# A conv-attention-mixture block: router sums from raw tokens, one-pass normalisation, earlier gate, plain fp32 first products

## The chip, the cores and the metric

The kernel runs on one core of one Trainium2 chip. A core has five engines that run their own instruction streams and wait for each other on semaphores: TensorE (PE; its weight loads appear as PEld), VectorE (DVE), ScalarE (ACT), GpSimd (POOL) and SyncE (SP), which here only issues transfers. The metric is the device time of one launch in microseconds (us); lower is better.

## What is computed

Four images of 64 channels and 16 x 16 points go through two layers. The first is attention over the 256 points of each image, its output gated by a number per image. The second is attention and a mixture of experts over the same points as tokens. A router picks two of eight experts per image, from the mean of the normalised tokens.

```python
feat = mean(x, (2, 3)) + max(x, (2, 3))
complexity = sigmoid(w_ce2 @ silu(w_ce1 @ feat))         # one number per image
x = x + wproj @ attention(x) * complexity
t = tokens(x)                                            # 4 x 256 x 64
t = t + attention(ln(t))
z = ln(t)                                                # (t - mean) * rstd, over the 64 channels
logits = mean(z, over the 256 tokens) @ Wr + br          # 4 x 8
w = softmax(logits); w = softmax(w * min(1, capacity / loads)); two experts with the largest w
h = gelu(z @ W1[e] + b1[e]);  y = h @ W2[e] + b2[e]      # for the two chosen experts
t = t + ln(w0 * y0 + w1 * y1 + z) * gamma + beta
```

## The kernel before

All of it is one hand-written program; the order on each engine is the order in which the code stands. Images are handled in two pairs (p = 0, 1), since two images of 64 channels fill the 128 partitions, and tokens in two halves (h) of 128.

*First layer.* Scores go to PSUM, VectorE takes each row's maximum (`row_max`, L494), ScalarE the exponentials (`exponentials`, L364), TensorE transposes the probabilities (L839), ScalarE copies them (`keep_probsT`, L369), TensorE multiplies them with the values (`attend`, L848). The gate's numbers come from a small product over `feat` (L912), an exponential on ScalarE (`hid_e`, L403), three steps on VectorE (L579, L581, L583), a product (`cpx_ps`, L923), an exponential (`cpx_e`, L407), and a write on VectorE (L589) into the last column of the values, so every `attend` waits for it (`gate_kept`). At the same time GpSimd splits all first expert weights into a high part and a low rest of a shorter format, fp32r (L295, L297), so that the first products can be made of two fp32r passes.

*Second layer.* VectorE forms the new tokens (`residual`) and their moments `mv`, ScalarE the inverse deviation `rstd` (L377). The tokens are centred (`cent`) and then multiplied by `rstd` (`z`), for the first pair of the second normalisation on GpSimd (L301, L309), for the second pair on VectorE (L538, L548). The router's sums (`sum_tokens`, L876) are products of `cent` with `rstd`; VectorE masks them (`zsum`, L645), a product with `wr` gives the logits (L962), then come maximum, exponential (L434), its inverse (`r_inv`, L654), a product for the loads, its inverse (`load_inv`, L659), the top two, and a register load of their numbers on three engines (`chosen`, L253). GpSimd adds beta to the tokens (`tokb`, L317).

*Experts.* z is split into high and low parts too (`zparts`), transposed per image (`transpose_parts`, L887) and copied (`keep_zpT`, L389). The chosen first weights are copied into place (`gather_first`, L260 and L446), the biases too (L264). `hidden` (L981) multiplies, once per image; ScalarE applies Gelu. Meanwhile VectorE forms the mixing weights (L677 to L697), ScalarE their tanh (L449), TensorE broadcasts them (L1009), and `mix` (L992) multiplies the hidden values with scaled second weights. `keep_warm` (L817) issues products whose result nobody reads, in counts given by the `WARM_` constants.

## Time and profile before

| | us |
|---|---|
| median of three runs | 51.45 (51.22 to 51.9) |
| profiled execution | 51.35 |
| its span from first to last instruction | 49.3 |
| TensorE / VectorE / ScalarE / GpSimd busy | 41.4 / 32.3 / 29.4 / 13.4 |
| mean granted clock of TensorE | 0.934 |

The profile is of one execution. The 2 us between its own time and its span lie outside the program's instructions. Busy shares are means over stages with different limits; what sets the end is read from the chain of waits and the timeline. Starts are counted from the beginning of the span, and a line such as L494 is a line of the kernel.

### The profile page before, as it was taken

To read this page: it belongs to the slowest core of one execution; us is meant where nothing else is said; L and a number is where in the kernel's file an instruction comes from. 1 tells how busy PE (TensorE), PEld (TensorE's weight loads), DVE (VectorE), ACT (ScalarE), POOL (GpSimd) and SP (SyncE) were. 2 spreads that over 40 slices of the span, in tenths; PEclk is the share of its full clock that TensorE was granted. 3 is DMA by queue.
4 is the path that set the end of the run, shared out by engine and by line. 5 is a ranking of instruction groups with operands and counts; after the bars stand their busy time and mean duration, and the time that the engine had idled before them with its cause. 6 is when DMAs were issued, how large, how long until landed. Compare 5 with 4: busy or idle time off the path is not lost.

```text
span 49.3 us, 957 instructions
## 1 busy us (share of the span) xinstructions
PE 41.4 (84%) x278; PEld 32.0 (65%) x280; DVE 32.3 (66%) x158; ACT 29.4 (60%) x82; POOL 13.4 (27%) x34
## 2 busy tenths in 40 slices
PE   3999999987999599989989999899768999994000
PEld 1337567867999196667769985657167988992000
DVE  1107047994778996492783899966496939689900
ACT  0905526989444336089299526189989996477300
POOL 5400016992004000000000095920480700034600
PEclk9999999999999999999999999999999999855555
DMA  0599792000000000000000000000000000000122
GB/s 0 108 371 338 202 366 90 0 0 0 0 0 13 0 0 7 0 0 0 0 0 0 0 0 0 0 13 0 7 0 0 0 0 0 0 0 0 53 66 101
DMA packets 1301, 2.14 MB, mean 43 GB/s; under 512 B 144, under 2 KB 656, under 8 KB 1296
## 3 DMA queue, kind: packets, MB, share of 16 engines
q1 hardware_dynamic: 1152, 1.82, 11.0%
q10 hardware_dynamic: 144, 0.26, 2.0%
q8 instruction: 2, 0.03, 0.2%
q14 instruction: 3, 0.02, 0.2%
HBM read 1.82 MB, written 0.26 MB: 42 GB/s over the span
## 4 chain that ended last, share of the span: by engine, by line
PE 56%; DVE 23%; ACT 6%; issue 6%; DVEq 2%
PE bankA L848 11%; PE bankA L817 7%; PE bankA L824 7%; DVE neg_max L494 6%; PE bankB L992 6%; PE bankB L839 5%; ACT probs L364 5%; PE bankA L981 5%; PE bankB L904 3%; PE bankB L817 2%; DVE stats L510 2%; DVE tok L529 2%; PE bankB L998 2%; DVEq L253 2%; DVE outs L775 1%
## 5 line engine op out<-in xcount | busy, mean ns | idle before, releaser
L364 ACT ACTIVATE probs<-bankA,neg_max 128x256 f32<-128x256 f32 x16 | 6.6, 473 | 3.6 <-DVE neg_max L494 3.6
L848 PE MATMUL bankA<-vals,probsT 128*128 128x65 f32 x64 | 8.1, 275 | 0.5 <-DVE vals L589 0.5
L848 PEld LDWEIGHTS bankA<-vals,probsT 128*128 128x128 f32 x64 | 7.7, 191 | 0.8 <-DVE vals L589 0.7
L494 DVE TENSOR_REDUCE neg_max<-bankA 128x2 f32<-128x512 f32 x8 | 5.2, 682 | 2.9 <-PE bankA L824 2.9
L369 ACT ACTIVATE probsT<-bankB 128x512 f32<-128x512 f32 x8 | 4.8, 603 | 2.1 <-PE bankB L839 2.0
L817 PE MATMUL bankA<-const-bfloat16-1.0 128*128 128x512 bf16 x15 | 5.0, 478 | 0.8 <-PEq L1064 0.8
L301 POOL TENSOR_TENSOR cent<-tok,mv 128x256 f32<-128x256 f32 x2 | 1.2, 614 | 16.3 <-DVE mv L517 16.3
L839 PE MATMUL bankB<-ident,probs 128*128 128x128 f32 x32 | 5.0, 280 | 0.4 <-ACT probs L364 0.2
L839 PEld LDWEIGHTS bankB<-ident,probs 128*128 128x128 f32 x32 | 3.5, 146 | 1.1 <-ACT probs L364 0.7
L992 PE MATMUL bankB<-w2s,hact 128*128 128x64 f32 x28 | 4.2, 304 | 0.0
L992 PEld LDWEIGHTS bankB<-w2s,hact 128*128 128x128 f32 x28 | 3.8, 214 | 0.2
L817 PEld LDWEIGHTS bankA<-const-bfloat16-1.0 128*128 128x128 bf16 x15 | 1.5, 112 | 2.5 <-issue 1.9
L454 ACT ACTIVATE hact<-bankA,b1s 128x256 f32<-128x256 f32 x8 | 3.1, 475 | 0.0
L981 PE MATMUL bankA<-zpT,w1s 128*128 128x256 f32 x16 | 2.4, 290 | 0.9 <-DVE w1s L260 0.7
L521 DVE RECIPROCAL rsum<-bankA 128x2 f32<-128x2 f32 x8 | 1.3, 168 | 2.5 <-PE bankA L848 2.2
L517 DVE BATCH_NORM_AGGREGATE mv<-stats 128x2 f32<-128x6 f32 x22 | 2.9, 168 | 0.0
L981 PEld LDWEIGHTS bankA<-zpT,w1s 128*128 128x128 f32 x16 | 2.0, 189 | 1.4 <-ACT zpT L389 1.2
L510 DVE BATCH_NORM_STATS2 stats<-tok 128x6 f32<-128x64 f32 x16 | 2.8, 214 | 0.0
L817 PE MATMUL bankB<-const-bfloat16-1.0 128*128 128x512 bf16 (+1 forms) x11 | 2.5, 354 | 0.1
L297 POOL TENSOR_TENSOR w1r<-w,w1r 128x1024 fp32r<-128x1024 f32 x1 | 2.4, 2353 | 0.1
L824 PE MATMUL bankA<-keys,x 64*128 64x256 f32 x16 | 2.3, 402 | 0.0
L340 POOL TENSOR_TENSOR gammas<-scaled,l 128x128 f32<-128x128 f32 x2 | 0.9, 431 | 5.3 <-ACT scaled L473 5.3
(142 smaller groups left out, 84.4 us busy)
## 6 DMA issues: line engine op xcount, KB each, us to landing
w<-in_w SPq DMA_DIRECT2D x1, 512.0 KB, 5.7
gx<-in_gx SPq DMA_DIRECT2D x1, 352.0 KB, 3.3
l<-in_l SPq DMA_DIRECT2D x1, 329.0 KB, 4.9
w2b<-in_w SPq DMA_DIRECT2D x1, 260.0 KB, 5.9
x<-in_x ACTq DMA_DIRECT2D x1, 256.0 KB, 2.8
out<-outs SPq DMA_DIRECT2D x2, 64.0 KB, 1.7
out<-outs SPq DMA_DIRECT2D x1, 128.0 KB, 2.0
l<-in_l SPq DMA_DIRECT2D x1, 64.0 KB, 2.6
```

What stands on the lines that cost most here:

```text
L364: nc.scalar.activation(probs[:, l, b, h], scores(b)[:, h], ACT.Exp, bias=neg_max[:, l, b, h:h + 1]).then_inc(probs_done, 1)
L369: nc.scalar.activation(probsT[:, l, b].rearrange("q k n -> q (k n)"), bankB[b][:, :], ACT.Copy).then_inc(pT_kept, 1)
L454: nc.scalar.activation(hact[:, b, k], bankA[b][:, k * N:(k + 1) * N], ACT.Gelu, bias=b1s[:, b, k:k + 1]).then_inc(h_done, 1)
L494: nc.vector.tensor_reduce(neg_max[:, l, b], scores(b), AX_X, ALU.max, negate=True).then_inc(max_done, 1)
L510: nc.vector.bn_stats(stats[:, l, b // PAIR, h, b % PAIR], src[:, h]).then_inc(stats_done, 1)
L517: nc.vector.bn_aggr(mv[:, l, p, PAIR * h + i], stats[:, l, p, h, i]).then_inc(mv_done, 1)
L817: nc.tensor.matmul(bank[:, 0:width], ones.to_broadcast([P, P]), ones.to_broadcast([P, width]), start=True, stop=True)
L824: mm = nc.tensor.matmul(scores(b)[:, h], q[:, h * P:(h + 1) * P], keys[rows_of, l, p], start=True, stop=True)
L839: mm = nc.tensor.transpose(bankB[b][:, kh * N + h * P:kh * N + (h + 1) * P], probs[:, l, b, h, kh * P:(kh + 1) * P], ident[:, :])
L848: mm = nc.tensor.matmul(attn(b)[:, h], probsT[:, l, b, kh, h * P:(h + 1) * P], vals[:, l, p, i, kh], start=kh == 0, stop=kh == HALVES - 1)
L981: mm = nc.tensor.matmul(bankA[b][:, k * N:(k + 1) * N], w1s[:, b, k, part], zpT[:, b], start=part == 0, stop=part == 1)
L992: mm = nc.tensor.matmul(mixed_half(b, h), hact[:, b, k, h * P:(h + 1) * P], w2s[:, b, k, :], start=k == 0 and (h == 0 or b >= PAIR), stop= ...
```

## The change

The gate's small steps stand earlier on VectorE, ScalarE and TensorE. The centred tokens go: (t - mean) * rstd is one operation with two scalars per partition, four of them per pair, each over 64 columns. `sum_tokens` multiplies the raw tokens with `rstd`; what the missing mean would add is taken out of the router's weights, from which their own mean over the channels is subtracted (a product with the constant `per_c`, L913 after, and an operation on VectorE, L601 after). The split into high and low parts goes, for weights and tokens: z is transposed once per pair (`transpose_normalised`) and the first products take plain fp32 over 64 rows per image (`hidden`, now once per pair). Weight copies are half as wide and dealt out differently, and the counts of `keep_warm` change.

On VectorE in the first layer, before (neg_max is a row maximum, hid the gate's three steps, the vals from cpx_e the gate's write):

```order
L494 TENSOR_REDUCE neg_max<-bankA 128x2 [waits score_ready] x2
L579 TENSOR_SCALAR hid<-hid_e 32x4 [waits hide_done]
L581 RECIPROCAL hid_s<-hid 32x4 [waits gate_step]
L583 TENSOR_TENSOR hid<-bankB,hid_s 32x4 [waits gate_step]
L494 TENSOR_REDUCE neg_max<-bankA 128x2 [waits score_ready]
L499 COPY vals<-bankB 128x2x2x64 [waits val_ready]
L494 TENSOR_REDUCE neg_max<-bankA 128x2 [waits score_ready]
L589 TENSOR_SCALAR vals<-cpx_e 128x2x2x2 [waits cpxe_done]
L499 COPY vals<-bankB 128x2x2x64 [waits val_ready]
```

and after:

```order
L463 TENSOR_REDUCE neg_max<-bankA 128x2 [waits score_ready]
L539 TENSOR_SCALAR hid<-hid_e 32x4 [waits hide_done]
L541 RECIPROCAL hid_s<-hid 32x4 [waits gate_step]
L543 TENSOR_TENSOR hid<-bankB,hid_s 32x4 [waits gate_step]
L463 TENSOR_REDUCE neg_max<-bankA 128x2 [waits score_ready]
L547 TENSOR_SCALAR vals<-cpx_e 128x2x2x2 [waits cpxe_done]
L468 COPY vals<-bankB 128x2x2x64 [waits val_ready]
L463 TENSOR_REDUCE neg_max<-bankA 128x2 [waits score_ready] x2
L468 COPY vals<-bankB 128x2x2x64 [waits val_ready]
```

The three steps stand behind the first maximum instead of the second, and the gate's write ahead of the values' first copy.

On VectorE at the router, before (cent and z are the second pair's tokens, zsum the masked sums):

```order
L538 TENSOR_TENSOR cent<-tok,mv 128x256 [waits mv_done]
L548 TENSOR_TENSOR z<-cent,rstd 128x256 [waits rstd_done,cent_done]
L645 TENSOR_TENSOR zsum<-own_half,bankA 128x2 [waits half_done,zsum_ready] x2
L649 TENSOR_REDUCE r_nmax<-bankA 4x1 [waits lg_ready]
L651 TENSOR_TENSOR zparts<-z,zparts 128x4x64 [waits high_done]
L654 RECIPROCAL r_inv<-r_sum 4x1 [waits rexp_done]
L656 TENSOR_SCALAR rw<-r_exp,r_inv 4x8 [waits rt_step]
L659 RECIPROCAL load_inv<-bankA 4x8 [waits load_ready]
```

and after:

```order
L601 SCALAR_TENSOR_TENSOR wr<-l,bankB 128x8 [waits wrm_ready]
L606 TENSOR_TENSOR zsum<-own_half,bankA 128x2 [waits half_done,zsum_ready] x2
L510 TENSOR_SCALAR z<-tok,mv,rstd 128x64 [waits rstd_done]
L510 TENSOR_SCALAR z<-tok,mv,rstd 128x64 x3
L611 TENSOR_REDUCE r_nmax<-bankA 4x1 [waits lg_ready]
L613 COPY ztT<-bankB 128x256 [waits ztT_ready]
L615 RECIPROCAL r_inv<-r_sum 4x1 [waits rexp_done]
L617 TENSOR_SCALAR rw<-r_exp,r_inv 4x8 [waits rt_step]
L620 RECIPROCAL load_inv<-bankA 4x8 [waits load_ready]
```

The normalising of the second pair now stands behind the masked sums, and a copy of the transposed pair (ztT) behind the logits' maximum.

On GpSimd, from the first layer to the register load of the chosen numbers, before:

```order
L293 TENSOR_SCALAR wr<-l 128x8 [waits l1_in]
L295 CAST w1r<-w 128x8x128 [waits w1_in]
L297 TENSOR_TENSOR w1r<-w,w1r 128x8x128 [waits w1_split]
L301 TENSOR_TENSOR cent<-tok,mv 128x256 [waits mv_done] x2
L309 TENSOR_TENSOR z<-cent,rstd 128x256 [waits rstd_done,cent_pool]
L312 TENSOR_TENSOR zparts<-z,zparts 128x4x64 [waits high_done]
L317 TENSOR_TENSOR tokb<-tok,l 128x256 [waits tok_done] x2
L253 TENSOR_LOAD top_id [waits top_done]
```

and after:

```order
L294 TENSOR_SCALAR z<-tok,mv,rstd 128x64 [waits rstd_done]
L294 TENSOR_SCALAR z<-tok,mv,rstd 128x64 x3
L301 TENSOR_TENSOR tokb<-tok,l 128x256 [waits tok_done,zsum_kept]
L301 TENSOR_TENSOR tokb<-tok,l 128x256 [waits tok_done]
L250 TENSOR_LOAD top_id [waits w1_in,w2_in,top_done]
```

The weight operations and the centring are gone; the bias additions (tokb) now wait for the masked sums.

The core of the diff (the semaphores' names and the loss of the split's buffers are left out):

```diff
-WARM_START, WARM_KEYS, WARM_TOKENS, WARM_NORM, WARM_LOGITS, WARM_ROUTING = 6, 4, 2, 7, 3, 6
+WARM_START, WARM_KEYS, WARM_TOKENS, WARM_NORM, WARM_LOGITS, WARM_ROUTING = 6, 4, 2, 7, 3, 9
+WARM_HIDDEN, WARM_MIX = 3, 1
...
# GpSimd
+            pool.memset(per_c[:, :], -1.0 / (C * N)).then_inc(consts_done, 1)
...
-            pool.tensor_copy(w1r[:, :, 0], w1[:, :, :]).then_inc(w1_split, 1)
-            pool.wait_ge(w1_split, 1)
-            pool.tensor_tensor(w1r[:, :, 1], w1[:, :, :], w1r[:, :, 0].bitcast(F32), ALU.subtract).then_inc(w1_split, 1)
...
+            for h in range(HALVES):
+                for i in range(PAIR):
+                    at = PAIR * h + i
+                    done = pool.tensor_scalar(z[:, 1, 0, h, i], tok[:, 1, 0, h, i], mv[:, 1, 0, at, 0:1],
+                                              rstd[:, 1, 0, at:at + 1], ALU.subtract, ALU.mult)
+            done.then_inc(z_pool, 1)
+            pool.wait_ge(zsum_kept, PAIRS)
...
+            for b in (1, 3):
+                ids[b] = chosen(mybir.EngineType.Pool, b)
+                for k, e in enumerate(ids[b]):
+                    gather_first(pool, b, k, e, w1_pool)
+                for k, e in enumerate(ids[b]):
+                    gather_bias(pool, b, k, e, b1_pool)
# ScalarE
-            exponentials(0, 0)
             act.wait_ge(hid_ready, 1)
             nc.scalar.activation(hid_e[:, :], hid_ps, ACT.Exp, scale=-1.0).then_inc(hide_done, 1)
+            exponentials(0, 0)
+            act.wait_ge(cpxu_ready, 1)
+            nc.scalar.activation(cpx_e[:, :], cpx_ps, ACT.Exp, scale=-1.0).then_inc(cpxe_done, 1)
             exponentials(0, 1)
...
             inverse_deviation(1, 0)
-            high_part(0)
             inverse_deviation(1, 1)
-            high_part(1)
+            act.wait_ge(ztT_ready, 1)
+            nc.scalar.activation(ztT[:, 0], zT_ps(0), ACT.Copy).then_inc(ztT_act, 1)
...
+            for k, e in enumerate(chosen(mybir.EngineType.Activation, 2)):
+                nc.scalar.activation(w1s[:, 2, k:k + 1], w1[:, bass.ds(e, 1)], ACT.Copy).then_inc(w1_act, 1)
# VectorE
             def normalise(l, p):
...
+                for h in range(HALVES):
+                    for i in range(PAIR):
+                        at = PAIR * h + i
+                        nc.vector.tensor_scalar(z[:, l, p, h, i], tok[:, l, p, h, i], mv[:, l, p, at, 0:1],
+                                                rstd[:, l, p, at:at + 1], ALU.subtract, ALU.mult).then_inc(z_done, 1)
...
+            for k, e in enumerate(ids[0]):
+                gather_first(nc.vector, 0, k, e, w1_dve)
             dve.wait_ge(stanh_done, 1)
             nc.vector.tensor_scalar(s_den[:, :], s_tanh[:, :], 1.0, None, ALU.add).then_inc(wt_step, 1)
-            gather_first(nc.vector, 0, 0, ids[0][0], w1_dve)
# TensorE
+            pe.wait_ge(hid_done, 1)
+            nc.tensor.matmul(cpx_ps, gx[0:HID, GX["wce2"]], hid[:, :], start=True, stop=True).then_inc(cpxu_ready, 1)
             values(0, 0, x, mvp[:, :])
...
+            pe.wait_ge(consts_done, 4)
+            nc.tensor.matmul(wrm_ps, per_c[:, :], l1[0:C, L1["wr"]], start=True, stop=True).then_inc(wrm_ready, 1)
             keep_warm(bankB[0], WARM_NORM)
             sum_tokens(0)
             sum_tokens(1)
...
+            transpose_normalised(0)
+            transpose_normalised(1)
             keep_warm(bankA[0], WARM_LOGITS)
-            transpose_parts(0)
...
+                    for i in range(PAIR):
+                        b, rows = PAIR * p + i, slice(C * i, C * (i + 1))
+                        mm = nc.tensor.matmul(bankA[b][:, k * N:(k + 1) * N], w1s[rows, b, k], ztT[rows, p],
+                                              start=True, stop=True)
                 mm.then_inc(h_ready, 1)
...
             hidden(0)
-            hidden(1)
-            pe.wait_ge(zpT_kept, B)
+            keep_warm(bankB[1], WARM_HIDDEN)
             pe.wait_ge(widiag_done, 1)
             pe.wait_ge(tanh_done, 1)
             nc.tensor.matmul(wi_ps.rearrange("q b w k -> q (b w k)"), ones4[0:B, :],
...
-            hidden(2)
-            hidden(3)
+            hidden(1)
+            keep_warm(bankB[1], WARM_MIX)
             mix(0)
```

## Rows read from the trace of the kernel before

**Rows 1.** Chain of waits at the first gate: start, length, what.
```profile
10.76 0.62 DVE vals L589
...
11.43 1.11 PE bankA L848 x8
```

**Rows 2.** Timeline, 7 to 11.4: start, length, engine, line, operation, count, [idle before].
```profile
7.04 0.69 DVE L494 TENSOR_REDUCE neg_max<-bankA 128x2 f32<-128x512 f32 x1 [0.56 <-PE bankA L824]
...
8.23 0.71 PE L830 MATMUL bankB<-mvp,x 128*128 128x128 f32 x4
...
8.67 0.25 DVE L579 TENSOR_SCALAR hid<-hid_e 32x4 f32<-32x4 f32 x1 [0.34 <-ACT hid_e L403]
...
8.78 0.60 PE L839 MATMUL bankB<-ident,probs 128*128 128x128 f32 x4
...
8.99 2.35 POOL L297 TENSOR_TENSOR w1r<-w,w1r 128x1024 fp32r<-128x1024 f32 x1
...
9.36 0.38 PE L923 MATMUL bankB<-hid,gx 32*128 32x4 f32 x2
9.67 0.71 PE L830 MATMUL bankB<-mvp,x 128*128 128x128 f32 x4
...
9.83 0.40 DVE L499 COPY vals<-bankB 128x256 f32<-128x256 f32 x1
...
9.97 0.84 ACT L364 ACTIVATE probs<-bankA,neg_max 128x256 f32<-128x256 f32 x2
```

**Rows 3.** Timeline, 30.4 to 33.6: the second normalisation and the router.
```profile
30.43 0.65 DVE L538 TENSOR_TENSOR cent<-tok,mv 128x256 f32<-128x256 f32 x1
...
30.66 0.20 ACT L377 ACTIVATE rstd<-lnv 128x4 f32<-128x4 f32 x1
...
30.75 0.82 POOL L317 TENSOR_TENSOR tokb<-tok,l 128x256 f32<-128x256 f32 x1
...
31.11 0.75 DVE L548 TENSOR_TENSOR z<-cent,rstd 128x256 f32<-128x256 f32 x1
31.13 0.52 PEld L876 LDWEIGHTS bankA<-rstd,cent 128*128 128x128 f32 x4 [0.15 <-DVE cent L538]
31.78 0.21 DVE L645 TENSOR_TENSOR zsum<-own_half,bankA 128x2 f32<-128x2 f32 x2
32.47 0.26 ACT L434 ACTIVATE r_exp<-bankA,r_nmax 4x8 f32<-4x8 f32 x1 [0.16 <-DVE r_nmax L649]
32.84 0.38 PE L887 MATMUL bankB<-ident,zparts 128*128 128x128 f32 x2
...
32.85 0.15 DVE L654 RECIPROCAL r_inv<-r_sum 4x1 f32<-4x1 f32 x1
33.38 0.20 DVE L659 RECIPROCAL load_inv<-bankA 4x8 f32<-4x8 f32 x1
```

**Rows 4.** Timeline, 35.1 to 39.9: weight copies, tanh, hidden and mixing products.
```profile
35.16 0.16 DVE L677 TENSOR_SCALAR s_den<-s_tanh 4x8 f32<-4x8 f32 x1 [0.89 <-ACT s_tanh L439]
35.20 0.40 POOL L260 CAST w1s<-w1r 128x256 fp32r x1 [2.85 <-DVE top_id L667]
35.30 0.45 DVE L260 CAST w1s<-w1r 128x256 fp32r x1
36.69 0.30 ACT L449 ACTIVATE wi_diag<-s_diff,s_inv 4x8 f32<-4x8 f32 x1
...
37.80 1.20 PE L981 MATMUL bankA<-zpT,w1s 128*128 128x256 f32 x8 [0.15 <-issue]
38.84 1.06 PE L992 MATMUL bankB<-w2s,hact 128*128 128x64 f32 x8
```

**Rows 5.** A pair's scores; then stretches: length, TensorE busy (count), granted clock, DMA.
```profile
5.88 1.14 PE L824 MATMUL bankA<-keys,x 64*128 64x256 f32 x8
...
41.90:42.75 0.85, 0.85 (x9) 1.00 0.00 0
42.75:44.85 2.10, 2.10 (x11) 0.50 0.00 0
```

More of the change, by code:

```diff
@@ L203, in build @@
         aT_ps, mvp_ps = bankA[0][:, 0:C], bankB[3][:, 0:C]
+        wrm_ps = bankB[2][:, 16:16 + E]
         hid_ps, cpx_ps = bankB[2][0:HID, 0:B], bankB[2][:, 8:8 + B]
@@ L319, in _ @@
             pool.wait_ge(top_done, 1)
-            ids = {1: chosen(mybir.EngineType.Pool, 1)}
             pool.wait_ge(w2_in, 16)
-            pool.wait_ge(w1_split, 2)
-            gather_first(pool, 1, 0, ids[1][0], w1_pool)
-            for k, e in enumerate(ids[1]):
-                gather_bias(pool, 1, k, e, b1_pool)
-            second, = chosen(mybir.EngineType.Pool, 2, first=1)
-            gather_first(pool, 2, 1, second, w1_pool)
-            ids[3] = chosen(mybir.EngineType.Pool, 3)
-            for k, e in enumerate(ids[3]):
-                gather_bias(pool, 3, k, e, b1_pool)
+            pool.wait_ge(w1_in, 16)
+            ids = {}
+            for b in (1, 3):
[4 more added lines that the diff above has]
+                    gather_bias(pool, b, k, e, b1_pool)
             pool.wait_ge(wi_kept, 1)
@@ L436, in _ @@
             nc.scalar.preload_act_table(ACT.Gelu)
-            keep_zpT(0)
             act.wait_ge(topn_done, 1)
             nc.scalar.activation(s_tanh[:, :], top[:, :], ACT.Tanh, scale=-0.5, bias=top_half[:, :]).then_inc(stanh_done, 1)
-            for b in range(1, B):
-                keep_zpT(b)
             act.wait_ge(top_done, 1)
-            act.wait_ge(w1_split, 2)
-            for b, first in ((1, 1), (3, 0)):
-                for k, e in enumerate(chosen(mybir.EngineType.Activation, b, first), start=first):
-                    nc.scalar.activation(w1s[:, b, k:k + 1], w1r[:, :, :, :].bitcast(F32)[:, bass.ds(e, 1)],
-                                         ACT.Copy).then_inc(w1_act, 1)
+            act.wait_ge(w1_in, 16)
+            for k, e in enumerate(chosen(mybir.EngineType.Activation, 2)):
+                nc.scalar.activation(w1s[:, 2, k:k + 1], w1[:, bass.ds(e, 1)], ACT.Copy).then_inc(w1_act, 1)
             act.wait_ge(sw_done, 2)
@@ L921, in _ @@
             transpose_probs(0, 0)
-            pe.wait_ge(hid_done, 1)
-            nc.tensor.matmul(cpx_ps, gx[0:HID, GX["wce2"]], hid[:, :], start=True, stop=True).then_inc(cpxu_ready, 1)
             values(0, 1, x, mvp[:, :])
@@ L967, in _, with hidden @@
                              stop=True).then_inc(load_ready, 1)
-            for b in range(1, B):
-                transpose_parts(b)
             keep_warm(bankA[0], WARM_ROUTING)
-            def hidden(b):
-                pe.wait_ge(zpT_kept, b + 1)
-                for done, count in ((w1_dve, (2, 2, 3, 3)), (w1_pool, (0, 1, 2, 2)), (w1_act, (0, 1, 1, 3))):
-                    if count[b]:
-                        pe.wait_ge(done, count[b])
-                for k in range(K):
-                    for part in range(2):
-                        mm = nc.tensor.matmul(bankA[b][:, k * N:(k + 1) * N], w1s[:, b, k, part], zpT[:, b],
-                                              start=part == 0, stop=part == 1)
+            def hidden(p):
+                if p == 0:
+                    pe.wait_ge(ztT_act, 1)
+                else:
+                    pe.wait_ge(ztT_dve, 1)
+                for k in range(K):
+                    if p == 0:
+                        pe.wait_ge(w1_dve, k + 1)
+                    else:
+                        pe.wait_ge(w1_act, k + 1)
+                    pe.wait_ge(w1_pool, K * p + k + 1)
+                    for i in range(PAIR):
+                        b, rows = PAIR * p + i, slice(C * i, C * (i + 1))
+                        mm = nc.tensor.matmul(bankA[b][:, k * N:(k + 1) * N], w1s[rows, b, k], ztT[rows, p],
+                                              start=True, stop=True)
                 mm.then_inc(h_ready, 1)
```

121 lines of the change are left out of this document (39 added, 82 removed).

## The prediction

> **What bounds the kernel now.** I read the chain of waits first, since it names the work that ended last at each moment, then the timeline around the two places where the change moves work, and the granted clock by stretch. All times are microseconds of the profiled execution (51.35 in all, against a median of 51.45).
>
> The chain lies on TensorE for most of the span; I stay with three stretches.
>
> *The gate of the first layer.* The first attention product starts at 11.43, released by VectorE's write of the gate (L589) [rows 1]. That write covers 8 numbers per partition and still lasts from 10.76 to 11.38. GpSimd's split of the first weights (L297) runs from 8.99 to 11.34, and the write ends 0.04 behind it [rows 2]. So what is late here is not the gate's chain but GpSimd's 2.35 operation, which VectorE's small operation could not pass.
>
> *The router.* VectorE centres and normalises the second pair of images at 30.43 to 31.08 and 31.11 to 31.86. TensorE's second token sum starts at 31.13, behind the first of these; then come the logits, the exponential (32.47), its inverse (32.85) and the loads' inverse (33.38) [rows 3]. VectorE and GpSimd take turns here: GpSimd's bias addition of 30.75 lasts 0.82 and ends (31.57) 0.49 after the centring, and the normalising, issued at 31.11, ends 0.29 after that addition.
>
> *The experts.* The second half of the hidden products starts at 37.80, mixing starts at 38.84, and it keeps TensorE occupied to 44.85 [rows 4, 5]. The granted clock is 1.00 (2.4 GHz) up to 42.75 and 0.50 (1.2 GHz) from there, while mixing goes on [rows 5].
>
> **The change, part by part.**
>
> *Split gone, gate early: -0.84.* The sigmoid's three small steps now follow the first row maximum (7.04 + 0.69 = 7.73). From the first step's start to the gate's product is 9.36 - 8.67 = 0.69 today, of which 0.1 may be waiting for GpSimd; I take 0.59, so the product starts at about 8.3, behind all scores, and holds TensorE for 9.67 - 9.36 = 0.31. From 8.61 TensorE has two value blocks and two groups of four transposes, at 8.78 - 8.23 = 0.55 and 0.45 each (four transposes take 0.60 to their last end, and the next product can follow after three quarters of it) [rows 2]: 2.0 in all, so the first attention product can start at 10.6. The gate's exponential and write then lie at 8.7 to 9.2, since nothing of GpSimd is in their way. Gain 11.43 - 10.59 = 0.84. The cover is thin: ScalarE's exponentials take 0.84 per image [rows 2], and the second image's now start 0.4 later, behind a later row maximum; where they become the bound, 0.5 is left. Between -0.9 and -0.5.
>
> *Normalising in one pass, first layer: 0.* Four 64-column operations replace a centring and a 256-column product. Without GpSimd 256 columns stream in 0.29 (the turns above), so I put one of the four at 0.12. TensorE may begin after two of them, and it is itself occupied until then. Bounds: -0.1 to +0.1.
>
> *Token sums from raw tokens: +0.03.* The second sum no longer waits for the centring (31.08) but for the deviation (30.66 + 0.20 = 30.86) [rows 3]. That would give 0.25. But a product for the weights' mean now stands ahead of the warm-up products and both sums; the gate's product, the nearest row, holds TensorE 0.31, and only 0.15 was idle ahead of the second sum. So the sum starts at about 31.2; as the normalising no longer stands ahead of the masked sums (31.78), the logits start within 0.03 of before. Between -0.2 and +0.2.
>
> *Router behind the logits: +0.75.* Two things are put ahead of it. ScalarE now copies the transposed first pair before the exponential: transposes (0.38) and copy come to 0.42 behind the 32.47 of today. VectorE normalises the second pair between the masked sums and the logits' maximum; TensorE transposes it (0.38, as the pair at 32.84), VectorE copies it (0.40, as the values at 9.83), and only then comes the inverse of 32.85 [rows 2, 3]. Started at 31.95, four operations of 0.12 end at 32.45, and the inverse comes 0.8 behind that, at 33.27: +0.42, level with ScalarE's path. But the same masked sums release GpSimd's two bias additions, 0.49 each when they have their turn. By the turns in [rows 3] an addition gets between two of VectorE's four; each one that does so adds 0.3 to 0.5. I take one: +0.75. With none +0.42, with both +1.3.
>
> Here the Trainium skill speaks against the change. Its page "SBUF — State Buffer", section "SBUF: two separate sides", says that VectorE and GpSimd share a port pair as an exclusive lock, held for a whole instruction by whoever starts first, and that a VectorE operation with two inputs in SBUF or in a two-port mode needs it. The rows of the gate and of the router agree: VectorE's operation ended 0.04 and 0.29 behind GpSimd's. By that rule every one of four short operations can lose its turn, and both additions get in; if the two engines only shared bandwidth, neither would.
>
> *From the loads' inverse to mixing: +0.2.* Before, mixing starts 38.84 - 33.38 = 5.46 behind it. In the new order both weight copies stand ahead of the weights' step (L677, 35.16, 1.78 behind the inverse). The first copy takes 0.45 today, waiting for GpSimd's 0.40 [rows 4]; two of half the width, each with a GpSimd copy to pass, I put at 0.75. Between that step and the tanh's end (36.99) lie 1.83, from which the two copies go, 0.35 where they are not hidden by waits: the tanh ends 4.0 behind the inverse instead of 3.61. Before, TensorE was still in the hidden products by then; now it waits for the tanh, then does the weights' broadcast (0.31), the second hidden block (below) and one warm-up product (0.2): mixing at 5.65. Bounds 0 and +0.45.
>
> *First products in plain fp32 over 64 rows: 0.* Four products of 64 rows x 256 columns, counted in eight passes, hold TensorE as the scores of a pair do: 1.14 to the last end, against 38.84 - 37.80 = 1.04 from start to start for the old block [rows 4, 5]. The new one covers two images as the old eight passes did. If the passes didn't run in pairs, as those of the scores do, each block would cost up to 0.7 more.
>
> *Sum:* -0.84 + 0.03 + 0.75 + 0.2 = +0.14, where the 0.03 is inside the 0.75 already: +0.1. 51.35 + 0.1 = 51.45, and I say 51.4.
>
> **The rivals.**
> 1. *Both additions get between VectorE's four.* For it: the strict turns of [rows 3]. Against: the additions wait for a semaphore first, and the four may be through. The inverse comes 1.3 late instead of 0.75: 51.35 + 0.65 = 52.0; with the upper bound of the tail 52.3. It is slower than before from the point where the second addition starts before VectorE's fourth operation. The page's lock rule gives this rival's time.
> 2. *None gets between.* Router +0.42: 51.35 - 0.84 + 0.42 + 0.2 = 51.1, with the lower bounds of sums and tail 50.7.
> 3. *The clock's fall moves.* From 42.75 on the last products take about twice as long: the stretches show 9 products in 0.85 and 11 in 2.10 [rows 5]. If the fall stays at its time of the span, a shift of mixing counts almost double (52.5 for rival 1, 50.8 for rival 2); a fall behind the last product gives 0.9 back (50.5). For it: the run's own spread, 51.22 to 51.9. Against: nothing shows which way.
> 4. *The products aren't paired:* +0.9, 52.3. Against: the scores' rows have the same shape.
>
> **How the numbers follow.** Forecast (one addition in between) 0.45; rival 1 0.22; rival 2 0.21; rival 3 0.08, half each way; rival 4 0.04. The range 50.5 to 52.5 runs from rival 2 with a kind clock to rival 1 with an unkind one. A measurement can tell about 2% from no change, that is 50.4 and 52.5: faster 0.12 (rival 2 with its lower bounds and the clock), slower 0.14 (rivals 1 and 4 with theirs), within 0.74.
>
> **What would show it.** The gate's write should take under 0.25 and the first attention product start near 10.6; if it starts past 11, ScalarE is the bound. The second token sum should start 0.84 before 31.2; the first half's copy on ScalarE should end right ahead of the exponential; among VectorE's four normalising operations one should last about 0.5 beside a bias addition. The tanh should end 4.0 behind the loads' inverse, with TensorE waiting for it. I am wrong if GpSimd's additions don't delay VectorE, or if the granted clock falls elsewhere among the mixing products.

## The result, and the profile after

| | us |
|---|---|
| before, on the same chip | 51.77 median of 6 (51.22 to 52.14) |
| after | 53.93 median of 6 (53.12 to 54.78) |
| after to before | 1.0295 (95% interval 1.0229 to 1.0361): slower, about 1.5 us |

Four of ten executions of the changed kernel took 54.6 to 54.8, the first profiled one among them; this ratio and those further on leave out such long executions of any kernel, so that a ratio need not be that of the medians, and the rows below are of a second profiled execution, of 53.14 (span 50.95), unless something else is said.

The two profiles, cut where the same step stands in both. Each cut is the start of a named operation; the mixing starts with the first product of `mix`.

| stretch | before | after | difference | predicted |
|---|---|---|---|---|
| start to first row maximum | 7.04 | 7.12 | +0.08 | 0 |
| to the first attention product | 4.39 | 3.50 | -0.89 | -0.84 |
| to the second layer's first scores | 7.79 | 8.75 | +0.96 | 0 |
| to the loads' inverse | 14.16 | 15.82 | +1.66 | +0.75 |
| to mixing | 5.46 | 5.66 | +0.20 | +0.2 |
| to the end of the span | 10.42 | 10.11 | -0.31 | 0 |
| sum | 49.26 | 50.95 | +1.69 | +0.1 |

Two rows of this table are far off the forecast: the first layer's normalising and the router.

*The gate*, on the timeline (start, length, engine, line, operation, count, [idle before]); it answers to [rows 1, 2]:

```profile
7.12 0.69 DVE L463 TENSOR_REDUCE neg_max<-bankA 128x2 f32<-128x512 f32 x1 [0.56 <-PE bankA L782]
...
9.00 0.17 DVE L547 TENSOR_SCALAR vals<-cpx_e 128x8 f32<-128x8 f32 x1
...
10.61 0.85 PE L806 MATMUL bankA<-vals,probsT 128*128 128x65 f32 x6
```

The write that lasted 0.61 before takes 0.17, and attention starts 3.49 behind the first maximum instead of 4.39.

*The first layer's normalising*, the chain of waits (start, length, what, count), from the normalising of the first pair to the second layer's first scores:

```profile
15.05 0.90 DVE z L510 x4
...
15.99 0.34 PE bankB L813
...
18.15 0.90 DVE z L510 x4
...
19.43 1.07 PE bankA L782 x8
```

In the kernel before, the chain stays on TensorE from the first layer's attention products through the first pair's transposes:

```profile
14.26 1.79 PE bankA L848 x16
...
16.11 0.38 PE bankB L817
16.49 0.23 PE bankB L855 x2
```

So VectorE's four 64-column operations, which I had put beside TensorE's work, now hold TensorE up, twice 0.90.

*The router*, timeline; it answers to [rows 3]:

```profile
32.11 0.16 DVE L606 TENSOR_TENSOR zsum<-own_half,bankA 128x2 f32<-128x2 f32 x1 [0.29 <-PE bankA L834]
32.19 1.68 DVE L510 TENSOR_SCALAR z<-tok,mv,rstd 128x64 f32<-128x64 f32 x4
...
32.35 1.24 POOL L301 TENSOR_TENSOR tokb<-tok,l 128x256 f32<-128x256 f32 x2 [1.22 <-DVE zsum L606]
...
33.79 0.15 DVE L611 TENSOR_REDUCE r_nmax<-bankA 4x1 f32<-4x8 f32 x1
...
33.97 0.26 ACT L408 ACTIVATE r_exp<-bankA,r_nmax 4x8 f32<-4x8 f32 x1 [0.66 <-DVE r_nmax L611]
...
35.17 0.20 DVE L620 RECIPROCAL load_inv<-bankA 4x8 f32<-4x8 f32 x1
```

and the four operations alone (shortest, median and longest, ns):

```profile
L510 DVE TENSOR_SCALAR z<-tok,mv,rstd x4: 304/472/679, 32.2 to 33.6; 128x64 f32<-128x64 f32 x4
```

Both bias additions run inside the 1.68 of the four: two of the four last over 0.6, two 0.3. The logits were done by 32.52 (L921, 32.32 + 0.20), and VectorE came to their maximum at 33.79.

*From the loads' inverse to mixing*, timeline; it answers to [rows 4]:

```profile
35.07 2.14 PE L775 MATMUL bankA<-const-bfloat16-1.0 128*128 128x512 bf16 x9
...
37.40 1.14 PE L944 MATMUL bankA<-ztT,w1s 64*128 64x256 f32 x8 [0.19 <-DVE w1s L257]
...
38.47 0.83 PE L775 MATMUL bankB<-const-bfloat16-1.0 128*128 128x512 bf16 x3
...
38.59 0.30 ACT L418 ACTIVATE wi_diag<-s_diff,s_inv 4x8 f32<-4x8 f32 x1 [1.11 <-DVE s_inv L654]
...
39.23 0.39 PE L971 MATMUL bankB<-wi_diag,ones 4*128 4x16 f32 x2
39.55 1.13 PE L944 MATMUL bankA<-ztT,w1s 64*128 64x256 f32 x8
```

Mixing starts at 40.84. The hidden blocks in plain fp32 take 1.13 to 1.14, as a pair's scores do [rows 5]. All of mixing runs at a granted clock of 1.00 (2.4 GHz) here (columns: length, busy time and count of PE, PEld, DVE, ACT, POOL, then granted clock, DMA share, GB/s), where before it fell in its middle [rows 5]:

```profile
40.84:45.85 5.01, 5.01 (x38) 4.50 (x38) 3.69 (x21) 4.10 (x11) 0.30 (x2) 1.00 0.00 0
```

So mixing takes 5.01 where it took 6.01 (38.84 to 44.85). Next to nothing of this reaches the end. VectorE's last output operations, before and after:

```profile
46.03 0.86 DVE L775 SCALAR_TENSOR_TENSOR outs<-gam,rstd,tokb 128x64 f32<-128x64 f32 x3
...
47.95 0.86 DVE L733 SCALAR_TENSOR_TENSOR outs<-gam,rstd,tokb 128x64 f32<-128x64 f32 x3
```

They end 8.05 behind the first mixing product before and 7.97 after. So 0.08 of the 0.31 in the last row of the table lies ahead of that end; the other 0.23 lies behind it, where only the last output transfer is left (2.37 before, 2.14 after). The run with the wide first layer (below) has the clock at 1.00 through all of mixing as well, and its last stretch is 10.38, as long as before. The 0.31 is therefore not the clock's. Where the fall lies goes by the execution: in the one of 54.68 it lies 3.0 behind the first mixing product, and there VectorE's last output ends 8.73 behind it.

### The profile page after: what moved, and what is told of

The parts are those of the page before. It is cut to its first block, busy times and chain, and to the rows that moved or that the text cites. A ratio compares the mean times of both kernels' runs of the same rounds, so it can differ in the third digit from the quotient of the medians.

```text
span 52.5 us, 959 instructions
## 1 busy us (share of the span) xinstructions
PE 44.5 (85%) x282; PEld 32.5 (62%) x285; DVE 32.6 (62%) x165; ACT 27.6 (53%) x76; POOL 9.3 (18%) x34
## 2 busy tenths in 40 slices
DMA packets 1301, 2.14 MB, mean 41 GB/s; under 512 B 144, under 2 KB 656, under 8 KB 1296
## 4 chain that ended last, share of the span: by engine, by line
PE 73%; DVE 14%; ACT 4%; issue 2%; DVEq 1%
PE bankA L775 13%; PE bankA L806 10%; PE bankB L955 9%; PE bankA L782 8%; PE bankB L797 7%; DVE z L510 7%; PE bankB L775 5%; PE bankA L944 4%; ACT probs L346 3%; DVE neg_max L463 3%; PE bankB L861 2%; PE bankB L788 2%; PE bankA L955 2%; PE bankB L961 2%; PE bankA L834 2%
## 5 line engine op out<-in xcount | busy, mean ns | idle before, releaser
L775 PE MATMUL bankA<-const-bfloat16-1.0 128*128 128x512 bf16 x18 | 7.3, 569 | 0.8 <-PEq L1026 0.8
L294 POOL TENSOR_SCALAR z<-tok,mv,rstd 128x64 f32<-128x64 f32 x4 | 2.3, 583 | 26.2 <-ACT rstd L359 26.2
L955 PE MATMUL bankB<-w2s,hact 128*128 128x64 f32 x28 | 4.9, 339 | 0.2 <-issue 0.2
L955 PEld LDWEIGHTS bankB<-w2s,hact 128*128 128x128 f32 x28 | 4.6, 250 | 0.2
L775 PEld LDWEIGHTS bankA<-const-bfloat16-1.0 128*128 128x128 bf16 x18 | 2.2, 132 | 4.0 <-issue 3.8
L510 DVE TENSOR_SCALAR z<-tok,mv,rstd 128x64 f32<-128x64 f32 x12 | 3.6, 368 | 0.0
L775 PE MATMUL bankB<-const-bfloat16-1.0 128*128 128x512 bf16 (+1 forms) x14 | 3.1, 336 | 0.2 <-issue 0.2
L782 PE MATMUL bankA<-keys,qrys 64*128 64x256 f32 x16 | 2.3, 402 | 0.0
L944 PE MATMUL bankA<-ztT,w1s 64*128 64x256 f32 x16 | 2.3, 402 | 0.0
L775 PEld LDWEIGHTS bankB<-const-bfloat16-1.0 128*128 128x128 bf16 x17 | 1.4, 101 | 1.5 <-issue 0.7
```

Source lines behind the costliest of these rows:

```text
L510: nc.vector.tensor_scalar(z[:, l, p, h, i], tok[:, l, p, h, i], mv[:, l, p, at, 0:1], rstd[:, l, p, at:at + 1], ALU.subtract, ALU.mult).th ...
L775: nc.tensor.matmul(bank[:, 0:width], ones.to_broadcast([P, P]), ones.to_broadcast([P, width]), start=True, stop=True)
L782: mm = nc.tensor.matmul(scores(b)[:, h], q[:, h * P:(h + 1) * P], keys[rows_of, l, p], start=True, stop=True)
L944: mm = nc.tensor.matmul(bankA[b][:, k * N:(k + 1) * N], w1s[rows, b, k], ztT[rows, p], start=True, stop=True)
L955: mm = nc.tensor.matmul(mixed_half(b, h), hact[:, b, k, h * P:(h + 1) * P], w2s[:, b, k, :], start=k == 0 and (h == 0 or b >= PAIR), stop= ...
```

## The experiments

Theory after the result: three things cost time, the 64-column operations of the first layer (+0.96), GpSimd's two additions between VectorE's four (rival 1), and what stands ahead of the router's softmax. Its rivals: the clock among the warm-up products, and the plain fp32 products.

### What the changed kernel loses

**The additions behind VectorE's four.**

```diff
-            pool.wait_ge(zsum_kept, PAIRS)
+            pool.wait_ge(z_done, HALVES * PAIR * (PAIRS + 1))
```

> The changed kernel, with GpSimd's two bias additions released by the end of VectorE's four normalising operations instead of by the masked sums. Theory 'turns' (the additions get between VectorE's four): the four shrink from 1.61 to 0.9 (4 x 0.22), the router's exponential and all behind it come 0.6 to 0.7 earlier, and the total falls by 0.6 to 0.7, by more if TensorE's clock then stays up. Rival 'width' (four short operations are slow by themselves): the four stay above 1.4 and the total moves by less than 0.2.

Measured: 52.00 (51.86 to 52.47); ratio to before 1.0058 (0.9981 to 1.0135). Timeline:

```profile
31.60 0.98 DVE L510 TENSOR_SCALAR z<-tok,mv,rstd 128x64 f32<-128x64 f32 x4
...
32.66 1.23 POOL L301 TENSOR_TENSOR tokb<-tok,l 128x256 f32<-128x256 f32 x2 [2.12 <-DVE z L510]
...
33.88 0.20 DVE L620 RECIPROCAL load_inv<-bankA 4x8 f32<-4x8 f32 x1
```

The same four operations take 0.98 instead of 1.68, and the inverse comes 15.11 behind the second layer's first scores (18.77) instead of 15.82. The additions cost 0.70, where the prediction's terms for rival 1 and rival 2 differ by 0.88 (1.3 - 0.42); 0.95 of the router's +1.66 is something else. The time fell by more than that, from about 53.2 to 52.0: the other 0.58 between the two profiles lies ahead of the first row maximum (6.54 against 7.12), which the edit does not touch.

**The second pair's normalising ahead of the masked sums** (the additions then come behind it too).

```diff
+            normalise(1, 1)
             for p in range(PAIRS):
                 dve.wait_ge(zsum_ready, p + 1)
...
-            normalise(1, 1)
             dve.wait_ge(lg_ready, 1)
```

> The changed kernel, with the second pair normalised ahead of the masked sums (where the kernel before had it). Theory 'place': VectorE idles from 30.03 to 31.56 there, so the four operations fit ahead of the sums, the logits' maximum comes at about 32.1 instead of 33.23, and the total falls by 1.0 to 1.2, by more if the clock stays up in the router. Rival 'turns alone': what costs is the meeting with GpSimd and not the place, so this gives no more than the run that only delays the additions (0.6 to 0.7).

Measured: 52.48 median (51.5 to 52.7), too far apart for a ratio; its trace tells more. Timeline:

```profile
31.58 0.98 DVE L510 TENSOR_SCALAR z<-tok,mv,rstd 128x64 f32<-128x64 f32 x4 [0.46 <-ACT rstd L359]
...
33.09 0.15 DVE L611 TENSOR_REDUCE r_nmax<-bankA 4x1 f32<-4x8 f32 x1 [0.29 <-PE bankA L921]
...
33.45 0.38 ACT L405 ACTIVATE ztT<-bankB 128x256 f32<-128x256 f32 x1 [1.91 <-PE bankB L844]
...
33.73 0.24 ACT L408 ACTIVATE r_exp<-bankA,r_nmax 4x8 f32<-4x8 f32 x1
...
34.54 0.20 DVE L620 RECIPROCAL load_inv<-bankA 4x8 f32<-4x8 f32 x1
```

Here the four stand beside TensorE's sums, and the maximum waits for the logits again. The inverse comes 14.66 behind the first scores (19.88): another 0.45 back, 0.50 left against before. Both steps together are 1.16, within the 1.0 to 1.2 that the first expectation gave to the place. The exponential now waits for ScalarE's copy.

**Six warm-up products instead of nine** ahead of the hidden products (`WARM_ROUTING`).

```diff
-WARM_START, WARM_KEYS, WARM_TOKENS, WARM_NORM, WARM_LOGITS, WARM_ROUTING = 6, 4, 2, 7, 3, 9
+WARM_START, WARM_KEYS, WARM_TOKENS, WARM_NORM, WARM_LOGITS, WARM_ROUTING = 6, 4, 2, 7, 3, 6
```

> The changed kernel with 6 instead of 9 warm-up products ahead of the hidden products. Theory 'own products': at the low clock the nine last to 38.18 although the weights are there at 36.98, so with six the hidden products start about 1.2 earlier where the clock is low, and 0 to 0.2 earlier where it is full; the total falls by 0.6 or more. Rival 'tanh': TensorE waits for the tanh (38.34) before the second hidden block anyway, so the total falls by at most 0.9 in the low-clock executions and by nothing in the others.

Measured: 53.14 median (52.64 to 53.65), ratio 1.0171 (1.0075 to 1.0267). Its profile has the inverse 15.82 behind the scores and mixing 5.66 behind the inverse, both as with nine. At the upper clock the three products more cost nothing. What sets its span below that of the changed kernel (50.45 against 50.95) lies ahead of the first row maximum, 6.60 against 7.12, and that differs between executions of one kernel. Why two of its runs were about a microsecond longer than the other two stays open; there is no profile of one.

**The first layer's normalising as before**, on the changed kernel: centring on GpSimd for the first pair, on VectorE ahead of the queries for the second, then one product of 256 columns.

```diff
-            normalise(0, 0)
+            normalise_wide(0)
...
-            normalise(0, 1)
+            centre_second()
...
+            normalise_wide(1)
```

> The changed kernel with the first layer's normalisation as it was before (256 columns wide, centring apart: on GpSimd for the first pair, on VectorE ahead of the queries for the second). Theory 'width': the four operations of 0.22 cost 0.9 where the old one cost 0.42, twice, and hold TensorE; the second layer's scores start about 0.8 earlier than 18.88 and the total falls by 0.6 to 0.9. Rival 'cover': TensorE is occupied there anyway, and less than 0.3 comes back.

Measured: 52.69 median (51.84 to 53.74), ratio 1.0017 (0.9923 to 1.0112). Two of its executions took 51.84 and 51.90, the other two 53.47 and 53.74; why stays open. VectorE is off the chain of waits again:

```profile
14.79 0.38 PE bankB L793
15.17 0.25 PE bankB L831 x2
...
17.99 1.06 PE bankA L800 x7
```

From the first attention product (10.07) to the second layer's scores (17.92) are 7.85 instead of 8.75: all but 0.06 of the 0.96 comes back. VectorE's own rows say why. The four narrow operations take 0.97 and stand in the path; the wide product takes 0.42, as in the kernel before (0.42 at 15.74, 0.41 at 18.38), and the centring was done beside other work (on VectorE at 16.34, 0.43):

```profile
14.49 0.42 DVE L526 TENSOR_TENSOR z<-cent,rstd 128x256 f32<-128x256 f32 x1
```

The run restores the width and the separate centring together, so it does not tell the two apart. That 64 columns take more than a quarter of the 0.42 could be seen in the trace of the kernel before, at an operation beside which GpSimd is idle (timeline):

```profile
39.56 0.23 DVE L710 TENSOR_SCALAR w2s<-w2b,wk 128x64 f32 x1
```

**All three together** (wide first layer, second pair's normalising early, six warm-up products).

> The changed kernel with three of its steps undone or mended together: the first layer's normalisation as before (centring, then one product of 256 columns), the second pair's normalisation of the second layer ahead of the masked token sums (so that GpSimd's additions come behind it), six warm-up products instead of nine ahead of the hidden products. If the loss was first layer +0.9, additions in between +0.7 to +1.1 and the clock's fall beside nine warm-up products, what is left is gate -0.88, router +0.5, tail +0.2: -0.2 against before, ratio 0.996 (0.990 to 1.003). If the loss lies in the plain fp32 products or elsewhere behind the logits, it stays above 1.015.

Measured: 51.22 (50.99 to 51.77), ratio 0.9947 (0.9906 to 0.9987). The stretches of its profile: gate -0.89, first layer +0.06, router 14.65 (+0.49), tail 5.67 (+0.2), together -0.14 or 0.997. So the loss is accounted for, and plain fp32 has no part in it.

**The copies behind the router's steps**, on top of that: ScalarE's copy of the transposed pair behind the exponential, VectorE's behind the choice of experts.

```diff
-            act.wait_ge(ztT_ready, 1)
-            nc.scalar.activation(ztT[:, 0], zT_ps(0), ACT.Copy).then_inc(ztT_act, 1)
...
             nc.scalar.preload_act_table(ACT.Gelu)
+            act.wait_ge(ztT_ready, 1)
+            nc.scalar.activation(ztT[:, 0], zT_ps(0), ACT.Copy).then_inc(ztT_act, 1)
```

> The kernel of the last run (first layer's normalisation as before, the second pair's normalisation ahead of the masked sums, six warm-up products), with the two copies of the transposed tokens moved behind the router's steps: ScalarE's behind the exponential and its table load, VectorE's behind the choice of experts. If the +0.5 left between the second layer's scores and the loads' inverse is ScalarE's copy ahead of the exponential (the exponential started 0.3 behind it, 0.49 behind the logits' maximum), the inverse comes 0.4 to 0.5 earlier and the whole is 0.3 to 0.5 shorter: ratio 0.986 to 0.989 against before. If TensorE's transposes behind the logits are what count, nothing changes (0.995). If the copies now hold back the weights' copies and the hidden products, it is slower than that.

Measured: 51.22 (50.93 to 51.46), ratio 0.9887 (0.9819 to 0.9956). The chain of waits:

```profile
31.72 0.59 PE bankB L861 x4
32.30 0.65 PE bankA L792 x3
32.96 0.14 PE bankA L943 x2
```

The exponential starts 0.19 behind the maximum instead of 0.65, but the inverse is only 0.09 earlier (14.56): behind the logits TensorE does the transposes and three warm-up products, and the loads' product waits for those. By the inverse the second of the three expectations held. The ratio is one that the first expectation names, but its interval reaches 0.9956, and the stretches of the profile account for 0.09 only.

**The loads' product ahead of the transposes**, on top of that.

```diff
-            transpose_normalised(0)
-            transpose_normalised(1)
             keep_warm(bankA[0], WARM_LOGITS)
             pe.wait_ge(rt_step, 1)
             nc.tensor.matmul(load_ps, r_inv[:, :].to_broadcast([B, B]), r_exp[:, :], start=True,
                              stop=True).then_inc(load_ready, 1)
+            transpose_normalised(0)
+            transpose_normalised(1)
             keep_warm(bankA[0], WARM_ROUTING)
```

> The run with the copies behind the router's steps, with TensorE's order changed as well: behind the logits first the three warm-up products, then the loads' product, and only then the two pairs' transposes. In that run the loads' product starts 0.41 behind the end of the softmax's inverse, 0.75 behind the first of the three warm-up products, which follow the transposes. If TensorE's queue (transposes, then warm-up products) is what is left of the router's loss, the product starts within 0.15 of the inverse's end, the loads' inverse comes about 14.2 behind the second layer's first scores (before: 14.16; without this edit 14.56), and the whole is 0.3 to 0.4 shorter than without it: 0.980 to 0.985 against before. If VectorE's steps (the product's wait for the two steps behind the inverse) are what holds it, it stays at 14.5 and the ratio at 0.987 to 0.990. If the transposes, now later, hold back the copies and the first hidden products, the gain shows up to the loads' inverse and is lost ahead of mixing (more than 5.7 from one to the other).

Measured: 50.60 (50.45 to 51.00), ratio 0.9836 (0.9766 to 0.9905). Timeline:

```profile
31.58 0.15 DVE L630 RECIPROCAL r_inv<-r_sum 4x1 f32<-4x1 f32 x1 [0.42 <-ACT r_exp L409]
...
31.78 0.19 PE L941 MATMUL bankA<-r_exp,r_inv 4*4 4x8 f32 x2
...
32.02 0.20 DVE L635 RECIPROCAL load_inv<-bankA 4x8 f32<-4x8 f32 x1
```

The product follows the inverse at once, the loads' inverse comes 14.21 behind the scores (before 14.16), and mixing 5.66 behind it. With this the router's +1.66 is divided: additions 0.70, normalising behind the masked sums 0.45, copies and TensorE's queue 0.45 (0.09 and 0.35), in the order in which the edits were made. The last 0.05 stays open.

### The granted clock among the warm-up products

**The changed kernel once more.**

> The changed kernel once more, unaltered, for a second profile of it. The execution profiled first was one of the longer ones; in it mixing starts 7.0 behind the loads' inverse, while the granted clock is at its lower level from 34.4 to 37.8 and nine warm-up products at 0.43 each stand ahead of the hidden products. If that stretch is what makes an execution of this kernel long, one of 53.1 to 53.3 shows no lower clock between 33 and 40 and mixing 5.65 behind the inverse, with the loss before the inverse (1.66 from the second layer's first scores) unaltered. If the nine products are the bound at full clock too, mixing stays at 6 or more behind the inverse.

Measured: 53.52 median (53.14 to 54.67), ratio 1.035 (1.027 to 1.0429). This is the execution shown above: no lower clock ahead of mixing, which starts 5.66 behind the inverse. In the execution of 54.68 (same columns as above):

```profile
31.60:34.42 2.82, 1.66 (x13) 0.79 (x11) 2.32 (x9) 1.37 (x4) 1.24 (x2) 1.00 0.03 6
34.42:37.84 3.42, 3.42 (x11) 1.24 (x11) 2.14 (x17) 1.45 (x4) 1.23 (x6) 0.50 0.01 2
```

and its timeline on TensorE:

```profile
33.37 0.44 PE L844 MATMUL bankB<-ident,z 128*128 128x128 f32 x2 [1.03 <-DVE z L510]
...
34.51 3.74 PE L775 MATMUL bankA<-const-bfloat16-1.0 128*128 128x512 bf16 x9
```

There the clock fell to 0.50 (1.2 GHz) after TensorE had stood idle for 1.03, waiting for the second pair; the nine products took 3.74 instead of 2.14 and became the bound, and mixing started 7.0 behind the inverse. That is 1.34 of the 1.55 by which this span is longer than the other one; behind the first mixing product it lost 0.77 more, and ahead of the first row maximum it was 0.56 shorter. It comes on top of the loss and does not explain it.

The idle time alone does not decide on the fall. In the execution of 53.14 TensorE stands idle as long at the same place, and its clock stays at 1.00:

```profile
33.92 0.44 PE L844 MATMUL bankB<-ident,z 128*128 128x128 f32 x2 [1.03 <-DVE z L510]
```

**Warm-up products put into that idle time.**

```diff
             transpose_normalised(0)
-            transpose_normalised(1)
             keep_warm(bankA[0], WARM_LOGITS)
+            transpose_normalised(1)
```

> The changed kernel with the three warm-up products of the logits put between the two pairs' transposes, so that TensorE works while it waits for VectorE's normalising of the second pair (about 1 us of idle time before). If that idle time is what lets the granted clock fall among the nine warm-up products, the longer executions vanish: all runs at 53.0 to 53.3. If the fall's place goes by something earlier, both groups stay (53.2 and 54.6).

Measured: 53.14 (52.73 to 53.52), ratio 1.0251 (1.0176 to 1.0325). None of the four executions is near 54.6. With four in ten for the changed kernel, four without one can be chance. That the idle time lets the clock fall is not shown; what else it takes stays open.

### What the gate's gain is due to

Three edits of the kernel before: the gate's steps in the new order with the split left where it is; the split held back until the gate is written; both.

```diff
             pool.wait_ge(w1_in, 16)
+            pool.wait_ge(gate_kept, 1)
             pool.tensor_copy(w1r[:, :, 0], w1[:, :, :]).then_inc(w1_split, 1)
```

> The kernel before with the gate's steps in the changed kernel's order alone (VectorE's three small steps behind the first row maximum, the gate's product ahead of the first values, its exponential ahead of the second image's); GpSimd's split of the first weights stays where it was. If GpSimd's split is what holds VectorE's small write of the gate back, the write still ends within 0.1 of the split's end (about 11.3 of the span) and the first attention product starts 5.4 to 5.6 behind the first scores product, as before: no gain, ratio 1.00. If the order of the gate's steps is what counts, the product starts 4.7 behind, 0.85 earlier: ratio 0.983.

> The kernel before, where GpSimd waits for the gate's write before it splits the first weights; the gate's order stays. If the split held the write back, the write takes under 0.25 and the first attention product starts about 5.1 behind the first scores product instead of 5.55 (gain 0.4 to 0.5, ratio 0.991), with the value blocks and transposes then last; the split moves to about 10.7 to 13 and may hold back other operations of VectorE there, which would give 0.2 to 0.5 of it back. If the order of the gate's steps is what counts, nothing changes: ratio 1.00.

> Both edits on the kernel before: the gate's steps early and GpSimd's split behind the gate's write. By either theory the first attention product starts 4.7 behind the first scores product (gain 0.85). If the split finds cover behind the gate, all of it arrives at the end: 0.85 of 51.8, ratio 0.983 to 0.985. If the split now holds back VectorE's statistics of the first layer or ScalarE's and TensorE's work behind them, half of it is lost: ratio 0.992.

| on the kernel before | first maximum to first attention product | time | ratio |
|---|---|---|---|
| nothing | 4.39 | 51.59 | |
| gate's order alone | 3.62 | 51.51 (50.19 to 52.62) | too far apart |
| split late alone | 3.84 | 50.62 (50.42 to 50.96) | 0.9835 (0.975 to 0.9921) |
| both | 3.50 | 50.81 (50.67 to 51.16) | 0.9849 (0.9783 to 0.9916) |

The first expectation missed. With the order alone the write did not wait for the split; on the timeline it is issued beside GpSimd's cast and ends 0.03 behind that, ahead of the split:

```profile
8.28 1.04 POOL L295 CAST w1r<-w 128x1024 fp32r<-128x1024 f32 x1 [0.98 <-DMA w<-in_w]
...
8.48 0.87 DVE L586 TENSOR_SCALAR vals<-cpx_e 128x8 f32<-128x8 f32 x1
...
9.41 2.37 POOL L297 TENSOR_TENSOR w1r<-w,w1r 128x1024 fp32r<-128x1024 f32 x1
...
10.22 1.00 PE L848 MATMUL bankA<-vals,probsT 128*128 128x65 f32 x8
```

and with the split late alone the write takes 0.15, and attention follows it at 10.70:

```profile
10.49 0.15 DVE L590 TENSOR_SCALAR vals<-cpx_e 128x8 f32<-128x8 f32 x1
```

So up to the first attention product either edit takes most of the gain (0.77 and 0.55 of 0.89). With the order alone, where the split runs on to 11.78, the stretch from there to the second layer's scores is 7.98 instead of 7.79; at these scores the order alone has gained 0.59, the late split alone 0.56, both 0.84. The held-back split costs next to nothing that this stretch shows: 7.78 alone, 7.84 with both. Both together make a kernel about 1.5% shorter than the kernel before (0.8 to 2.2%), and so shorter than the changed one, without any of the rest; by its time it can't be told from the late split alone.

**The bias additions behind the masked sums, in the kernel before**, with both edits above.

```diff
+            pool.wait_ge(zsum_kept, PAIRS)
             beta = l1[:, L1["beta"]].unsqueeze(1).to_broadcast([P, HALVES * PAIR, C])
```

> The kernel before with the gate's steps early, GpSimd's split behind the gate, and GpSimd's two bias additions behind the masked sums as in the changed kernel. If taking turns with the first addition is what stretches VectorE's centring from 0.3 to 0.65 there, the second token sum starts 0.2 to 0.35 earlier and the whole is 50.4 to 50.6 (ratio 0.978 to 0.981). If the additions then collide with VectorE's split of the second pair ahead of the softmax's inverse, it is 50.8 as without this edit, or longer.

Measured: 50.63 median (50.22 to 51.09, two near 50.2 and two near 51.1), no ratio. The mechanism missed: the centring still lasts 0.65, now because GpSimd's split of the first pair stands in that place (timeline):

```profile
28.78 0.72 POOL L313 TENSOR_TENSOR zparts<-z,zparts 128x256 fp32r<-128x256 f32 x1 [0.53 <-ACT zparts L387]
...
29.14 0.65 DVE L540 TENSOR_TENSOR cent<-tok,mv 128x256 f32<-128x256 f32 x1
```

The loads' inverse comes 14.16 behind the scores, as before. Nothing was gained there.

## Why the prediction was wrong, step by step

- **Split gone and gate early, -0.84: right** (-0.89), and its details too: the write takes 0.17, the first attention product starts at 10.61, and the chain of waits up to it lies on TensorE, so that ScalarE did not become the bound. What I credited to the split is not all the split's: with the split still there, the new order alone gains 0.77 up to attention, by passing ahead of it, and 0.59 up to the second layer's scores.
- **Normalising in one pass, first layer, 0: wrong, +0.96.** This step failed first. I put one 64-column operation at 0.12, from 256 columns in 0.29, and so four of them at no more than what they replace. The 0.29 was a misreading: it is what was left of an operation when GpSimd's had ended, while an undisturbed one of 256 columns takes 0.42 in the kernel before. Undisturbed, the narrow ones last 0.31 each, follow each other every 0.22 and end 0.98 after the first one's start; with 0.42 for four times the columns, most of the 0.31 is a part that does not shrink with them. The trace of the kernel before had a nearer row to price them by, 64 columns in 0.23 (L710, above). I also let TensorE be busy meanwhile; the centring had been off the path, and the four are on it. The Trainium skill has the warning, on "VectorE: DVE Perf Modes", section "The TRN2 errata — SBUF-src ops pay a fixed extra latency per instruction": each instruction pays a fixed cost, so many small tiles pay it many times; it tells of a measured fixed term of about 150 cycles at 0.96 GHz. An estimate from that is (150 + 64) / 0.96 GHz = 0.22 us for an operation of 64 columns. The traces agree with it from start to start (0.22); from its start to its end one operation lasts 0.31.
- **Token sums, +0.03: small, 0.14.** The second masked sum ends 12.77 behind the scores before and 12.91 after, within the bounds given (-0.2 to +0.2).
- **Router behind the logits, +0.75: wrong, 1.66 with the sums.** I took one addition between VectorE's four; both got in. That is rival 1, to which I gave 0.22, and for it the term was 1.3. Without additions it is still 0.95, where I had 0.42, and that has two places: standing ahead of the maximum, the four cost 0.45 by their own 0.98; and TensorE's transposes and warm-up products ahead of the loads' product, which I had counted as level with ScalarE's copy, cost 0.45 with that copy. On the turns the rule that the prediction cited (the Trainium skill, "SBUF — State Buffer", section "SBUF: two separate sides") was the better guide: with two additions waiting, two of the four operations lose a turn and last over 0.6 instead of 0.3.
- **Loads' inverse to mixing, +0.2: right in size (5.66), for another reason.** The tanh ends 3.72 behind the inverse (38.89 - 35.17 in the second profile), not 4.0. What TensorE does in between is three warm-up products, 38.47 to 39.30, and the weights' broadcast at 39.23 comes behind those, 0.34 behind the tanh's end.
- **Plain fp32 products, 0: right.** The blocks take 1.13 to 1.14; rival 4 is out.
- **Rival 3, the clock: wrong in its prices.** I gave back 0.9 for a fall behind the last product. In the execution shown the fall does come behind mixing, and VectorE's last output ends 0.08 earlier behind the first mixing product, no more. In the longer execution the clock cost 1.34 ahead of mixing, at a place that I had not named, and a fall early in mixing cost some more. The loss in the ratio stands without it.

Together: +0.96 from the first layer and 0.91 more at the router than forecast, less 0.31 at the end (most of it behind the last operation), are 1.56 of the 1.59 between the forecast sum (+0.1) and the profiled spans (+1.69).

## What to carry to other kernels

One wide operation cut into several narrow ones has to be priced by a narrow operation of that engine, start to start, and not by the wide one's length times the columns; and ask whether what it replaces had been on the path at all. When a small operation of one engine lasts far longer than its width, look at what the other engine, here GpSimd beside VectorE, runs at that time: the cure can be as little as one wait on the other engine. Work that is moved ahead of a latency-bound chain (transposes, copies, warm-up products) was cheapest here behind the chain's next product, where the engine would stand idle.

## What the runs showed of the hardware that was not expected

VectorE and GpSimd took turns operation by operation: with four operations queued on one side and two on the other, two of the four were stretched, to 0.6 and more from 0.31. The four undisturbed, in the run with the additions behind them (shortest, median and longest, ns):

```profile
L510 DVE TENSOR_SCALAR z<-tok,mv,rstd x4: 307/308/309, 31.6 to 32.3; 128x64 f32<-128x64 f32 x4
```

An operation on 8 numbers waited out most of a cast (0.87), but not the operation queued behind that cast.

GpSimd's form with two scalars per partition hardly gains by being narrow: four of 64 columns take 0.58 each, 2.25 in all, where one of 256 columns (`z` by a product, before) took 0.61. Here they lay beside other work:

```profile
L294 POOL TENSOR_SCALAR z<-tok,mv,rstd 128x64 f32<-128x64 f32 x4 | 2.2, 580 | 26.7 <-ACT rstd L359 26.7
```

The time to the first row maximum, work that none of the kernels changes much, differed between profiled executions from 6.46 to 7.64, and that of the clock's last fall from 3.0 to 8.4 behind the first mixing product. A fall in mixing did not always cost: in the three profiles with the fall 3.0, 3.2 and 3.7 behind the first mixing product VectorE's last output ends 8.53 to 8.73 behind it, and in the twelve others, with a later fall, 7.97 to 8.05. Single times of this kernel within a microsecond of each other say little. The stretches between named operations repeat far better: from the second layer's scores to the loads' inverse it is 14.15 to 14.16 in the kernel before and in all four edits of it.
